# Another order of the half-wise stages of a two-layer kernel, and more dummy matmuls

**Profile.** How to read it: one execution, slowest core, us unless ns; L and a number is a source line. 1 busy time by engine, 2 the same in 40 slices (tenths; PEclk the granted TensorE clock), 3 DMA queues, 4 the chain that set the end, 5 groups by cost and what they waited for, 6 DMA issues and landing times.

```text
span 386.3 us, 6926 instructions
## 1 busy us (share of the span) xinstructions
PE 313.7 (81%) x1963; PEld 244.9 (63%) x1964; DVE 227.3 (59%) x475; ACT 127.3 (33%) x222; POOL 221.7 (57%) x220
## 2 busy tenths in 40 slices
PE   3848898888949928695419899999999999999653
PEld 1335555576738827582305788888888888887442
DVE  1746888889594892757552454555545545453335
ACT  1227778753212003000302333433334333342210
POOL 7896831505353726647360448999979998007260
PEclk9969999998997986878758999999999999999886
DMA  6922399997314000009231035352626251103143
GB/s 181 302 102 69 129 342 372 347 341 256 109 44 173 2 0 0 0 2 354 81 122 42 28 98 156 135 199 94 204 95 198 90 200 41 41 27 93 44 122 122
DMA packets 35444, 51.77 MB, mean 134 GB/s; under 512 B 3328, under 2 KB 29920, under 8 KB 35040
## 3 DMA queue, kind: packets, MB, share of 16 engines
q1 hardware_dynamic: 29264, 28.44, 22.6%
q0 software_dynamic: 6016, 20.98, 16.4%
q10 hardware_dynamic: 144, 2.10, 1.3%
HBM read 33.91 MB, written 17.59 MB: 133 GB/s over the span
## 4 chain that ended last, share of the span: by engine, by line
PE 59%; DVE 17%; issue 7%; ACT 7%; POOL 5%; DMA 2%; another core or an unknown queue 1%; DVEq 1%; SPq 0%; ACTq 0%; POOLq 0%
PE pair L889 23%; PE scores L889 8%; PE scores L895 6%; PE pair L673 4%; DVE z L1268 3%; ACT pr L965 2%; PE pair L794 2%; DVE YO L1275 2%; PE bank L685 2%; PE pair L795 2%; POOL rstd L460 2%; PE scores L794 1%; PE pair L796 1%; POOL kh L476 1%; DVE stats L1126 1%
## 5 line engine op out<-in xcount | busy, mean ns | idle before, releaser
L543 POOL TENSOR_TENSOR kv<-CT 128x512 f32<-128x512 f32 x32 | 32.7, 1046 | 26.8 <-PE pair L796 19.8
L889 PE MATMUL pair<-s2h,h1h 128*128 x92 | 39.1, 425 | 1.6 <-issue 1.6
L889 PE MATMUL pair<-s2h,h1l 128*128 x92 | 37.0, 402 | 0.0
L889 PE MATMUL pair<-s2l,h1h 128*128 x92 | 36.8, 400 | 0.0
L986 ACT ACTIVATE HN<-X,mrs,rstd 128x256 f32<-128x256 f32 x20 | 10.5, 589 | 77.6 <-DVE mrs L1102 77.6
L1051 ACT ACTIVATE a<-a 128x512 f32<-128x512 f32 x23 | 14.5, 632 | 49.6 <-DVE a L1442 42.9
L889 PE MATMUL pair<-s3h,h2h 128*128 x92 | 26.7, 290 | 5.1 <-DVE h2l L1428 5.1
L1062 ACT ACTIVATE a<-a 128x512 f32<-128x512 f32 x23 | 14.5, 633 | 49.1 <-DVE a L1464 49.1
L895 PE MATMUL scores<-ident,a 128*128 128x128 f32 x184 | 26.3, 276 | 4.3 <-ACT a L1062 2.4
L1442 DVE TENSOR_TENSOR a<-pair,B 128x512 f32<-128x512 f32 x23 | 15.9, 692 | 23.3 <-PE pair L889 23.1
L501 POOL TENSOR_TENSOR s2l<-raw,s2h 128x2048 fp32r<-128x2048 f32 x6 | 27.7, 4616 | 0.5
(11 more groups left out here) (218 smaller groups left out, 829.8 us busy)
## 6 DMA issues: line engine op xcount, KB each, us to landing
raw<-in_w POOLq DMA_DIRECT2D x16, 512.0 KB, 4.1
raw<-in_w POOLq DMA_DIRECT2D x8, 1024.0 KB, 5.9
sorted_x<-zeros SPq DMA_DIRECT2D x8, 1024.0 KB, 10.7
xg<-sorted_x SPq DMA_DIRECT2D x23, 128.0 KB, 2.1
sorted_y<-yt SPq DMA_DIRECT2D x23, 128.0 KB, 1.7
B<-kernels SPq DMA_DIRECT2D x1, 2048.0 KB, 10.4
sorted_y<-zeros SPq DMA_DIRECT2D x2, 1024.0 KB, 11.7
B<-in_b ACTq DMA_DIRECT2D x1, 2048.0 KB, 6.7
```

What stands on the lines that cost most here:

```text
L543: pool.tensor_tensor(o, kk.unsqueeze(3).broadcast_to(shape), kk.unsqueeze(2).broadcast_to(shape), ALU.mult).then_inc(kv_done, 1)
L889: last = pe.matmul(o, a[:, j, :], w[:, bass.ds(e % 2, 1), j, :].rearrange("p o n -> p (o n)"), start=(j == 0 and m == 0), stop=(j == n_k - ...
```

**Timings so far.**

- median of 3 runs: 386.18 us (385.26 to 389.6)
- profiled execution, its own time: 388.06 us
- its span: 386.3 us
- PE (TensorE matmul) busy: 313.7 us (81%)
- DVE (VectorE) busy: 227.3 us (59%)
- POOL (GpSimd) busy: 221.7 us (57%)
- ACT (ScalarE) busy: 127.3 us (33%)
- chain that ended last, by engine: PE 59%, DVE 17%, issue 7%, ACT 7%, POOL 5%

**Computes.**

```python
x = x + tanh(g_xattn[0]) * attention(layernorm(x), ctx, ctx)
x = x + tanh(g_ffn[0]) * lora_experts(layernorm(x), base_W, router_W, A, B, biases)
# Hyena: kv = outer products of ctx rows, 16 heads of 8 x 8
q = layernorm(x)
kv = einsum('bhil,bhjl->bijhl', k, v)
y = causal_conv(kv, ssm_kernel) + kv * D
x = x + tanh(g_xattn[1]) * einsum('bijhl,bhil->bjhl', y, q)
# experts: softmax gate, top 2 of 8, three layers 256-512-512-256 with exact gelu
x = x + tanh(g_ffn[1]) * mixture_of_experts(layernorm(x), W1, b1, W2, b2, W3, b3, Wg, bg)
```

**Patch.** The turned gates of half 1 go ahead of the first convolution step, the turned rows of half 0 go to banks 6 and 7 (not to the convolution's own bank pair 4 and 5) behind the second `add_experts`, and those of half 1 go behind step 5. VectorE does `add_ffn(1)` ahead of the first `weigh`. In the second half of the steps, GpSimd's LN3 power of half 0 is placed behind products 11 and no longer behind products 9; the turned LN3 rows, the logits, the choice and the slots each move two steps on. GpSimd multiplies minus the mean by the inverse deviation, which VectorE did before. There are 22 dummy matmuls and no longer 12 behind the last turned outputs, and 32 new ones ahead of the wait for the plan.

```diff
@@ -84,6 +84,7 @@
         ve = sb("ve", [P, NB])
         rstd = sb("rstd", [P, NB])
         mrs = sb("mrs", [P, NB])
+        minus_mean = sb("minus_mean", [P, NB])
         minus_half = sb("minus_half", [P, NB])
         zeros = sb("zeros", [P, DM])
 
@@ -458,6 +459,8 @@
                 norms[0] += 1
                 pool.wait_ge(var_done, norms[0])
                 pool.tensor_tensor(rstd[:, first:end], ve[:, first:end], minus_half[:, first:end], ALU.pow).then_inc(rstd_done, 1)
+                pool.wait_ge(rstd_done, norms[0])
+                pool.tensor_tensor(mrs[:, first:end], minus_mean[:, first:end], rstd[:, first:end], ALU.mult).then_inc(mrs_done, 1)
 
             def inverse_deviations(first_part=NB // 2):
                 inverse_deviation(0, first_part)
@@ -573,7 +576,7 @@
                 products(n)
             for n in range(CH // 2, CH):
                 products(n)
-                if n == CH // 2 + 1:
+                if n == CH // 2 + 3:
                     inverse_deviation(0, HB)
                 if n >= CH - KF:
                     low_part_of_w2(1, n - (CH - KF))
@@ -581,9 +584,9 @@
             pool.wait_ge(cleared, 16 * N_CLEAR)
             pool.wait_ge(slots_done, 1)
             scatter(0, range(0, HB))
-            scatter(1, range(0, 2))
+            scatter(1, range(0, 1))
             inverse_deviation(HB, NB)
-            scatter(1, range(2, HB))
+            scatter(1, range(1, HB))
             pool.wait_ge(slots_done, 2)
             scatter(0, range(HB, NB))
             scatter(1, range(HB, NB))
@@ -843,28 +846,27 @@
             add_experts(0)
             for b in range(5, NB):
                 base(b)
+            turn_gates(1)
             convolve(0)
-            turn_gates(1)
-            turn_half(0, bank[4:6], HB)
             add_experts(1)
-            pe.wait_ge(ht_done, 6)
-            for n in range(1, 3):
+            turn_half(0, bank[6:8], HB)
+            for n in range(1, 6):
                 convolve(n)
             turn_half(1, bank[0:2], HB)
-            for n in range(3, CH // 2 + 2):
+            for n in range(6, CH // 2 + 2):
                 convolve(n)
             turn_outputs(0, bank[0:2])
-            convolve(CH // 2 + 2)
+            for n in range(CH // 2 + 2, CH // 2 + 5):
+                convolve(n)
             turn_pair(0, bank[6], earlier=NB + HB)
             turn_pair(1, bank[7], earlier=NB + HB)
-            convolve(CH // 2 + 3)
+            convolve(CH // 2 + 5)
             logits(0)
-            convolve(CH // 2 + 4)
+            convolve(CH // 2 + 6)
             count_before(0)
-            for n in range(CH // 2 + 5, CH):
-                convolve(n)
+            convolve(CH // 2 + 7)
             turn_outputs(1, bank[2:4])
-            warm_up(12, bank[4])
+            warm_up(22, bank[4])
             turn_pair(2, bank[6], earlier=NB + HB)
             turn_pair(3, bank[7], earlier=NB + HB)
             logits(1)
@@ -872,7 +874,7 @@
             for b in range(NB):
                 last = pe.matmul(bank[4][:, 0:NE], ones[:, :], chosen[:, b, :], start=(b == 0), stop=(b == NB - 1))
             last.then_inc(counted, 1)
-
+            warm_up(32, bank[5])
 
             pe.wait_ge(plan_done, 1)
 
@@ -974,7 +976,7 @@
 
             def query(b):
 
-                act.wait_ge(mrs_done, 1)
+                act.wait_ge(mrs_done, 2)
                 act.wait_ge(q_turned, b - 1)
                 act.activation(xn[b % 2][:, :], X[:, b, :], ACT.Identity, bias=mrs[:, b:b + 1],
                                scale=rstd[:, b:b + 1]).then_inc(xn_done, 1)
@@ -1004,7 +1006,7 @@
                 if b + 2 < NB:
                     query(b + 2)
 
-            norm(range(4, EARLY), 2)
+            norm(range(4, EARLY), 3)
             for k in (1, 2):
                 copy_pair(TURNED[k], HT[:, 2 * k:2 * k + 2, :, :])
             def sigmoid_part(half):
@@ -1025,22 +1027,22 @@
                 act.activation(s2h[:, e, :, :], raw2[:, :, :], ACT.Copy).then_inc(w2_high, 1)
 
             sigmoid_part(0)
-            norm(range(EARLY, NB), 3)
+            norm(range(EARLY, NB), 4)
             copy_pair(TURNED[3], HT[:, 6:8, :, :])
             sigmoid_part(1)
             high_part_of_w2(0)
             copy_gates(0)
-            norm(range(0, HB), 4)
             copy_gates(1)
-            norm(range(HB, NB), 5)
+            norm(range(0, HB), 5)
+            norm(range(HB, NB), 6)
             high_part_of_w2(1)
             act.wait_ge(x2_done, NB)
             act.dma_start(B2[:, :], to_all(b2, NE * HF)).then_inc(loaded_b2, 16)
-            norm(range(0, HB), 6)
+            norm(range(0, HB), 7)
             copied[0] += 2
             for k in range(2):
                 copy_pair(bank[6 + k], HT[:, 2 * k:2 * k + 2, :, :])
-            norm(range(HB, NB), 7)
+            norm(range(HB, NB), 8)
             act.wait_ge(gshift_done, 1)
             act.activation(gexp[:, :, :], gexp[:, :, :], ACT.Exp).then_inc(gexp_done, 1)
             act.activation(gelu_table[:, :], ones[:, 0:1], ACT.Gelu)
@@ -1090,17 +1092,13 @@
                     ins = dve.bn_aggr(mv[:, b, :], stats[:, b, :])
                 after(ins)
                 some = slice(batches[0], batches[-1] + 1)
+                dve.tensor_scalar(minus_mean[:, some], mv[:, some, 0], -1.0, None, ALU.mult)
                 dve.tensor_scalar(ve[:, some], mv[:, some, 1], EPS, None, ALU.add).then_inc(var_done, 1)
 
             def await_deviations():
 
                 norms[0] += 1
                 dve.wait_ge(rstd_done, norms[0])
-
-            def scaled_means(some):
-
-                dve.scalar_tensor_tensor(out=mrs[:, some], in0=mv[:, some, 0], scalar=-1.0, in1=rstd[:, some],
-                                         op0=ALU.mult, op1=ALU.mult).then_inc(mrs_done, 1)
 
             def norm(batches):
 
@@ -1187,22 +1185,19 @@
                     dve.wait_ge(loaded_x[1], 16)
                     statistics(range(FIRST, NB))
                     add_up(range(FIRST, NB))
-                    await_deviations()
-                    scaled_means(slice(FIRST, NB))
+                    norms[0] += 1
                 if b >= 2:
                     add_attention(b - 2)
             dve.wait_ge(stats_done, EARLY)
             add_up(range(EARLY))
             await_deviations()
-            scaled_means(slice(0, EARLY))
             norm(range(0, 2))
             add_attention(NB - 2)
             norm(range(2, 4))
             add_attention(NB - 1)
             dve.wait_ge(stats_done, NB)
             add_up(range(EARLY, NB))
-            await_deviations()
-            scaled_means(slice(EARLY, NB))
+            norms[0] += 1
             after(dve.tensor_copy(iota_rowsf[:, :], iota_rows[:, :]))
             dve.tensor_scalar(iota_rowsf[:, 0:1], iota_rowsf[:, 0:1], 1.0, None, ALU.subtract)
             dve.tensor_copy(iota_atf[:, :], iota_at[:, :])
@@ -1251,11 +1246,6 @@
                                              op0=ALU.mult, op1=ALU.add).then_inc(x3_done, 1)
                 dve.wait_ge(x3_done, (half + 1) * HB)
 
-            def deviations(half):
-
-                await_deviations()
-                scaled_means(slice(half * HB, (half + 1) * HB))
-
             z_ji = [zz[:, :, :, :].rearrange("p h b (j i) -> p (h b) j i", i=CD) for zz in z]
 
             def weigh(n):
@@ -1316,48 +1306,35 @@
             gate(1)
             add_ffn(0)
             add_up_half(0)
-            deviations(0)
-            copy_half(0, bank[4:6])
+            add_ffn(1)
+            copy_half(0, bank[6:8])
             dve.wait_ge(ht_done, 6)
             weigh(0)
-            sum_up(0)
-            add_ffn(1)
-            weigh(1)
             add_up_half(1)
-            sum_up(1)
-            weigh(2)
-            deviations(1)
-            sum_up(2)
-            weigh(3)
-            sum_up(3)
+            last = CH // 2 - 1
+            for n in range(1, last + 1):
+                weigh(n)
+                sum_up(n - 1)
             copy_half(1, bank[0:2])
-            last = CH // 2 - 1
-            for n in range(4, last + 2):
-                weigh(n)
-                if n > 4:
-                    sum_up(n - 1)
             dve.wait_ge(ht_done, 8)
+            sum_up(last)
+            weigh(last + 1)
             sum_up(last + 1)
             add_hyena(0, bank[0:2])
             weigh(last + 2)
             add_up_half(0)
             sum_up(last + 2)
-            deviations(0)
-            for n in (last + 3, last + 4):
+            for n in range(last + 3, last + 7):
                 weigh(n)
                 sum_up(n)
-            weigh(last + 5)
             choose(0)
-            sum_up(last + 5)
-            weigh(last + 6)
-            sum_up(last + 6)
+            weigh(last + 7)
+            sum_up(last + 7)
             give_slots(0)
-            for n in range(last + 7, CH):
-                weigh(n)
-                sum_up(n)
+            weigh(last + 8)
+            sum_up(last + 8)
```

(1 more changed line is left out.)

**Estimate beforehand.** In the convolution steps no engine was taken as full: TensorE waits for three half-wise stages in turn. The sum was 386.2 - 24.5 + 8 + 0.7 + 2.6 - 2 = 371 us, range 364 to 379 us.

**After the run.** The edit saved 4.6% of the run time.

The changed kernel takes 367.95 us (median of 10 runs, 365.35 to 370.73) against 386.01 us (10 runs, 383.09 to 389.6): a ratio of 0.9537, 95% interval 0.9496 to 0.9578. Its profiled execution took 368.74 us, with a span of 367.0 us.

What follows compares the result with a forecast made beforehand.

Steps and rivals of the forecast that it cites:

- The main cause: Convolution steps: TensorE's waits of 5.0, 7.9 and 3.7 us all lie on the path, 16.6 us that could go.
- what VectorE takes back: Convolution steps: stages between VectorE's weighings, roughly 2 us each, make TensorE wait for a weighing; about 8 us lost again.
- the dummy matmuls: Behind the last turned outputs, 22 at half clock take 8.1 us, losing up to 2.6 us; 32 others bring about 2 us.
- GpSimd's multiply: At the end of the kernel: GpSimd's extra multiply adds perhaps 0.7 us to the last LN.
- The clock behind the waits: Convolution steps: behind each wait the clock is at 1.2 GHz, about 2.6 us more each, 7.9 us for three.
- The 2 us for the other 32: Ahead of the expert phase: 32 dummy matmuls fill an idle stretch so it begins at a faster clock, about 2 us.

**Why the prediction held, and which of its steps missed.**

The change was forecast at 371 us (364 to 379 us) and takes 367.95 us. The main cause was forecast rightly; three other terms were off, in opposite directions: some 4 us too much for what VectorE takes back, some 2.6 us too little for the dummy matmuls. That the sum came within about 3 us is in part luck.

**The main cause: three waits of TensorE in the convolution, 16.6 us, leave the path.** They were 5.0 us for LN2 rows, 7.9 us for products that GpSimd held back behind LN3's power, and 3.7 us for the choice of experts. In the changed kernel 2.4 us of the second are left and nothing of the others. That the order of the stages does this is shown by a kernel with that order, GpSimd's multiply and the old number of dummy matmuls: 366.00 us beside 387.36 us, ratio 0.946 (0.940 to 0.953). Its two halves taken alone bring 16.5 us (second half of the steps) and 8.4 us (first half). The multiply is in all of these kernels and its own share was not measured; it does not take the waits away by itself, since with the first half of the steps in its old order TensorE still waited 3.4 us for the LN2 rows, and with the second half in its old order 9.4 us for the products and 3.7 us for the choice. With the first half, moving GpSimd's power alone behind two more products trades its wait of 9.4 us for one of 5.2 us behind the next step, and brings 4.7 of the 13.1 us that the whole order gains between the first and the last turned outputs; for the rest the other engines' stages had to move with it.

**The clock behind the waits: forecast 7.9 us for three slow steps, and the size was about right.** With dummy matmuls in the three waits of the kernel before, and nothing else changed, the steps behind them ran at 1.00 and the kernel took 379.03 us beside 387.36 us, 8.3 us less (ratio 0.982, 0.973 to 0.991). By the traces, what follows the waits took 2.3 us less in the first half of the steps and 5.5 us less in the second. The Trainium skill describes this in "TensorE: Matmul & The Clock Gate", section "HAM oscillation — how this bites in real kernels": a wait between bursts of matmuls that is long enough makes the next burst begin at the lower clock. The trace agrees: behind waits of 7.9 and 3.7 us one step took 5.3 and 5.4 us at 0.50, where two steps took 5.3 us at 0.98. One slow stretch is left in the changed kernel, 3.3 us at 0.52 behind the remaining wait.

**What VectorE takes back: forecast 8 us, and this term was mis-sized.** Of the 24.5 us of waits and slow steps, 20.6 us were gained (the last turned outputs begin at 156.95 and no longer at 177.58 us), 0.8 us of them ahead of the first step; so 4 to 5 us came back. In the first half next to nothing did: TensorE was busy 30.41 of 31.3 us at full clock and waited 0.9 us for weighings, with VectorE busy 26.97 us of the same stretch. In the second half TensorE waited 1.25 us for a weighing; the larger wait, 2.4 us with a slow step behind it, was for products that stand behind the power in GpSimd's order, and the power waited 4.8 us for VectorE's variance. So VectorE takes time back, but more by way of GpSimd than by its own weighings, where the forecast had put it.

**GpSimd's multiply: forecast to cost 0.7 us in the last LN, measured 0.3 us.** It took 0.21 us, and the first normed rows begin 6.07 us behind the last turned outputs where it was 5.76 us; from the end of the power to these rows it is 0.32 us where it was 0.23 us. Not forecast was that it helps elsewhere: with the first half in its old order, GpSimd's means begin the LN2 rows 0.31 us behind the power where VectorE's came 2.06 us behind it.

**The dummy matmuls: forecast to cost 2.6 us and bring 2 us; both steps missed.** The 22 were taken at the pace of the old 12, 0.37 us each, which was called half clock (the granted clock there was 0.62). They ran at full clock, 4.91 us, and TensorE still idled 0.88 us for the rows: no loss by an overrun, but the logits behind them took 2.86 us where they took 2.00 us. The old 12 in the new order, also at full clock, left 3.02 us idle, and the logits took 3.58 us. The 2 us for the other 32 had no row behind it, and they brought nothing: the first experts' matmuls behind them ran at half clock again (0.50 in 185.0 to 187.7 us). The first tile's rows reached ScalarE 3.0 us behind their turn and not 0.7 us, both in the changed kernel and in one with the new order, the old 12 and these 32. From the last turned outputs to the experts' first matmul it is 28.08 us with all dummies of the change, 26.70 us with the old ones, and 24.75 us before; forecast for the whole end was 1.3 us more than before, and up to that matmul alone it is 3.3 us, about 0.3 us in the LN, 0.9 us in the logits and 2.3 us at the first tile. From that matmul to the end it is 182.0 and 181.4 us in the two kernels with the 32, and 180.0 to 184.0 us in the six without. So the dummies are no part of the gain. Whether they cost time in the median is open: 367.95 us with all of them (before: 386.01 us) and 366.00 us with the old ones (before: 387.36 us), with overlapping intervals of the ratio.

**What to carry to other kernels.**

Where an engine with many short steps waits for another's in-order program, list for each such wait what that program does ahead of the work waited for, and move the whole chain behind it (power, normed rows, turned rows, logits), not the one blocked instruction alone, which here passed more than half of the wait on (9.4 us became 5.2 us). Count a wait of TensorE with the slow step behind it, here about 2.6 us more on waits of 3.7 to 7.9 us. Dummy matmuls that fill a wait gave back just that part; those ahead of the expert phase gave nothing: with and without them TensorE began to turn the first tile's rows 8.7 to 8.8 us behind the slots.

**What the runs showed of the hardware that was not expected.**

The clock didn't follow the length of the last idle stretch alone. In the changed kernel TensorE idled 2.44 us ahead of a step that then ran at 0.52, and 2.94 us ahead of the last turned outputs, behind which turned rows and dummies ran at 1.00. With the first half of the steps in its old order it idled the same 2.44 us ahead of the same step, which then ran at 1.00; shortly ahead of that it had idled 0.35 us, where it had idled 1.25 us in the changed kernel. No run separates what made the difference.

In both kernels that had 32 dummy matmuls ahead of the experts, ScalarE's first copy began 2.3 us later behind TensorE's turn than in those without, though TensorE's own record of the turned rows begins as early (8.7 to 8.8 us behind the slots); the cause stays open.
